# Banded attention on group-normalized rows: 64 in place of 48 of the statistics' tiles summed by transposes, and 98 more narrow filler products on TensorE

## The chip, the cores and the metric

The kernel runs on the eight cores of one Trainium2 chip (trn2), each core with its own program counter and its own copy of the inputs, with no exchange between cores. The metric is the device time in microseconds (us) of the slowest core. A profiled execution lists, for each core, its span (first to last instruction) and the mean granted clock of TensorE as a share of full speed.

## What is computed

The input `x` is 2 images of 128 rows of 256 tokens with 256 channels. The output is `x` plus an attention over each row, of the group-normalized `x`:

```python
def _gn(v, G=32, eps=1e-5):                      # mean and variance over a whole image
    g = v.reshape(B_, H_, W_, G, C_ // G)
    m = jnp.mean(g, axis=(1, 2, 4), keepdims=True)
    s = jnp.var(g, axis=(1, 2, 4), keepdims=True)
    return ((g - m) / jnp.sqrt(s + eps)).reshape(v.shape)

qkv = x2 @ w_in.T + b_in                         # x2: 256 rows of 256 tokens
scores = einsum('bhid,bhjd->bhij', q, k) / sqrt(D)      # 4 heads of 64 channels
scores = where(abs(i - j) <= 16, scores, -inf)
out = einsum('bhij,bhjd->bhid', softmax(scores), v)
y = out @ w_out.T + b_out
x = x + y
```

Each image belongs to four cores. A core does the attention of 32 rows of its own, but the mean and variance of a group run over the whole image, so each core reads its whole image once (its own 64 token tiles of 128 tokens, and the other 192) for the statistics alone.

## The kernel before

There are two stages. In the **first**, SP's queue loads the image into a ring of three slots in SBUF (`stat_ring`, 4 MB a slot), and three engines take statistics of what has landed. In the **second**, from `project_first` on, 16 pairs of rows go through projection, scores, softmax, weighing and output projection, which keep TensorE (PE in the profile) busy to the end; the change touches none of it.

The 256 tiles of the first stage come in three forms:

- Two units of 32 tiles are the core's own (`own_units`). PE also transposes them (L453), for the second stage.
- Three more units of 32 tiles and, in the kernel before, three of 16 (`TAIL`, units 5, 6 and 7) are *lane statistics*: VectorE (DVE) runs `bn_stats` on each group of 8 channels (`take_stats`, L1025), ScalarE (ACT) takes 8 or 6 of the 32 groups off it with two passes each (`sum_stats`, L768), GpSimd (POOL) makes deviations of the means (`deviations`, L966 and L970), and PE adds all up over the lanes with three products a unit (`meet_stats`).
- The last tiles are *quads* of four tiles, 512 KB each, 12 of them. PE transposes a quad into two PSUM banks (`turn_quad`, 8 transposes, L497), so that channels lie on lanes. Each bank (a half) is then one long `bn_stats` on DVE (`take_half`, L1033), or, for the second half of every other quad (`BY_ACT`), two passes on ACT (`sum_turned_half`, L783). Four banks are in use, so a half waits until the half four before it has been read.

The order of work is written out by hand, per engine. SP issues one load after another and waits only for a free slot; a slot is free when DVE and ACT are done with the unit that was in it. On PE the order is: the own tiles, then `meet_stats` of all units but the last two, then a run of filler products, then the quads with the last two `meet_stats` between them:

```python
            for u in range(len(UNITS) - 2):
                if u == own_units + 1:
                    pe.wait_ge(warm_made, 1)
                    keep_warm(EVEN_UP, width=D)
                meet_stats(u)
            keep_warm(WARM_BEFORE)
```

`keep_warm` issues products whose result nobody reads, of 64 columns (narrow, `width=D`) or 512 (wide). After the last quad, `finish` on DVE forms mean, variance and scale with small products on PE between (`meet_turned`, `meet_rest`), and then the first projection starts. `LATE_QUADS`, the last two quads, are met apart so that only they lie behind the last load. The loads of weights and mask stand behind the quads in SP's queue.

Of the kernel before, what the change touches and what calls it, by code (L numbers as in the profile page):

```python
# [22 lines left out]
TOGETHER = 2  # L23
SLOTS = 3
WHOLE = 32
TAIL = (16, 16, 16)

QUADS = 12
BY_ACT = (1, 3, 5, 7, 9)
LATE_QUADS = 2  # L30

HELP = {32: 8, 16: 6}

WARM_END, EVEN_UP, WARM_BEFORE = 3, 15, 12


def constants(seq, channels):
# [13 lines left out]


def banded_attention(nc, x_own, x_rest, w_in_t, w_out_t, b_in_c, b_out_r, mask_d, unit_mine_d, _, out):

    OWN, SEQ, C = x_own.shape
    REST = x_rest.shape[0]
    D = C // HEADS
# [16 lines left out]
    own_units = OWN * SEQ // P // WHOLE  # L74
    rest_units = (REST * SEQ // P - sum(TAIL) - TT * QUADS) // WHOLE
    UNITS = [WHOLE] * (own_units + rest_units) + list(TAIL)
    assert (sum(UNITS) + TT * QUADS) * P == (OWN + REST) * SEQ and own_units <= SLOTS
    assert (sum(TAIL) + TT * QUADS) % WHOLE == 0 and BY_ACT == tuple(range(1, QUADS - LATE_QUADS, 2))
    COUNT = (OWN + REST) * SEQ * GS
# [24 lines left out]
    with ExitStack() as ctx:  # L104
        def sb(name, shape, dt=F32):
            return ctx.enter_context(nc.sbuf_tensor(name, shape, dt))
# [4 lines left out]
        def sem(name):  # L111
            return ctx.enter_context(nc.semaphore(name))
# [30 lines left out]

        lane_turned = sb("lane_turned", [P, KH, QUADS, 2, 3])
        moved_turned = sb("moved_turned", [P, 2, KH, QUADS, 2])
        sum_turned = sb("sum_turned", [P, 2, len(BY_ACT)])
        same_group = sb("same_group", [P, HG, GS])
# [59 lines left out]
        ps_first = ps_o[:, 0, 0:GROUPS]  # L207
        ps_turned = ps_o[:, 0, 0:2 * KH * QUADS * 2].rearrange("p (s k q e) -> p s k q e", s=2, k=KH, e=2)
        ps_sums = ps_o[:, 1, 0:2 * 2 * GROUPS].rearrange("p (s g e) -> p s g e", s=2, e=2)
# [7 lines left out]
        stat_in = [sem(f"stat_in{i}") for i in range(SLOTS)]  # L217
        small_in = [sem(f"small_in{i}") for i in range(len(TAIL))]
        quad_in = [sem(f"quad_in{i}") for i in range(QUADS)]
# [121 lines left out]
        def summed_before(piece):  # L341

            return sum(helped.stop - helped.start for _, helped in map(groups_of, range(own_units, piece)))

        def is_act(q, k):

            return k == KH - 1 and q in BY_ACT

# [85 lines left out]
        def _(pe):  # L434
            def mm(o, l, r, start=True, stop=True):
                return pe.matmul(o, l, r, start=start, stop=stop)  # L436

            def keep_warm(n, place=ps_warm, width=RING):

                for _ in range(n):  # L440
                    mm(place[:, 0:width], wo_hi[:, 0, 0:P], wo_hi[:].rearrange("p k c -> p (k c)")[:, 0:width])
# [22 lines left out]
            def meet_stats(piece):  # L464

                u = piece
                gs, helped = groups_of(piece)
                end = piece == len(UNITS) - 1
                if piece >= own_units:

                    pe.wait_ge(lane_summed, 2 * summed_before(piece + 1))
                    mm(ps_sums[:, :, helped, 0], share_one[:], lane_sum[:, :, u - own_units, helped],
                       start=False, stop=False)

                pe.wait_ge(stat_taken, piece + 1)
                mm(ps_sums[:, 1, gs], share_one[:], lane_stat[:, u, gs, :, 2], start=False, stop=False)

                pe.wait_ge(squares_made, piece + 1)
                last = mm(ps_sums[:, :, gs], shares[UNITS[u]][:], lane_moved[:, :, u, gs], start=False, stop=end)
                if end:  # L480
                    last.then_inc(lanes_met, 1)

            def turn_quad(q):

                pe.wait_ge(quad_in[q], 16)
                for k in range(KH):
                    half = KH * q + k
                    before = half - 2 * KH
                    if before >= 0 and is_act(*HALVES[before]):

                        pe.wait_ge(turned_summed, 2 * (BY_ACT.index(before // KH) + 1))
                    elif before >= 0:
# [21 lines left out]
            def meet_rest():  # L514

                pe.wait_ge(turned_summed, 2 * len(BY_ACT))
                mm(ps_turned[:, :, KH - 1, 0:len(BY_ACT), 0], one_group, sum_turned[:], start=False, stop=False)

# [186 lines left out]
                "p (s k q e) -> p s k q e", s=2, k=KH, e=2), stop=False)  # L705
            pe.wait_ge(x_kept, PAIRS * KH)
            for u in range(len(UNITS) - 2):
                if u == own_units + 1:
                    pe.wait_ge(warm_made, 1)
                    keep_warm(EVEN_UP, width=D)  # L710
                meet_stats(u)
            keep_warm(WARM_BEFORE)
            pe.wait_ge(groups_set, 2)
# [34 lines left out]
        def _(act):  # L748
# [7 lines left out]
            def sum_stats(piece):  # L756

                u = piece
                _, helped = groups_of(piece)
                act.wait_ge(*piece_in(piece))  # L760
                for g in range(helped.start, helped.stop):
                    first = GS * g
                    for n, function in enumerate((ACT.Identity, ACT.Square)):

                        done = 2 * (summed_before(piece) + g - helped.start) + n
                        if done >= 3:
                            act.wait_ge(lane_summed, done - 2)
                        act.activation(trash(done)[:, 0:UNITS[u] * GS].rearrange("p (j c) -> p j c", c=GS),  # L768
                                       slot(piece)[:, :, first:first + GS], function, bias=minus_first[:, g:g + 1],
                                       accum_out=lane_sum[:, n, u - own_units, g:g + 1]).then_inc(lane_summed, 1)  # L770
# [543 lines left out]
```

## Time and profile before

| what | us |
|---|---|
| median of 3 runs (lowest to highest) | 371.38 (371.0 to 372.04) |
| the profiled execution's own time | 372.81 |
| its span, slowest core (core 1) | 371.3 |
| spans of all eight cores | 369.2 to 371.3 |
| PE busy / DVE busy / ACT busy | 311.0 / 275.7 / 202.7 |

The profiled execution took 1.5 us more than its longest span, and 1.4 us more than the median of the runs without a profile. Its times are counted from the first instruction of a core. A busy PE is a row of overlapping products, so the share of busy time says little there; the clock row and what ends a wait say more.

### The profile page before, as it was taken

How to read it: one execution, taken by the hardware profiler on the slowest of the kernel's cores; microseconds unless marked ns; L12 is line 12 of the kernel's file. 1: busy time of each engine (PE TensorE's matmuls, PEld its weight loads, DVE VectorE, ACT ScalarE, POOL GpSimd, SP SyncE). 2: the span in 40 equal slices, each digit the busy share in tenths (PEclk: the TensorE clock that was granted, in tenths of full speed). 3: DMA queues.
4: the chain of work that ended last, by engine and by line, in shares of the span. 5: the costliest groups of instructions: out<-in, count | busy, mean ns of one | idle time of the engine just before them, and what ended most of it. 6: DMA issues, size and time to landing. Idle time of an engine off the chain costs nothing.

```text
span 371.3 us, 11063 instructions; the slowest of 8 cores (369.2 to 371.3 us)
## 1 busy us (share of the span) xinstructions
PE 311.0 (84%) x4370; PEld 265.6 (72%) x4370; DVE 275.7 (74%) x522; ACT 202.7 (55%) x425; POOL 144.1 (39%) x111
## 2 busy tenths in 40 slices
PE   0086635137979999999999999999999999999997
PEld 0074434125967778988889888898888988889886
DVE  0097668599777898877686876868768687788895
ACT  0099999698437556365362643626346173460660
POOL 1010010010013997827447283562936639253011
PEclk9999975556798999999999999999999999999999
DMA  7999999999980310404133040441404314061006
GB/s 188 324 342 362 342 332 346 316 331 333 333 264 19 101 58 2 104 14 116 45 72 98 20 116 25 93 90 28 115 4 114 77 42 114 3 171 56 7 4 171
DMA packets 23075, 52.82 MB, mean 142 GB/s; under 512 B 1136, under 2 KB 18288, under 8 KB 22256
## 3 DMA queue, kind: packets, MB, share of 16 engines
q1 hardware_dynamic: 23024, 52.12, 46.8%
q8 instruction: 35, 0.57, 0.7%
q14 instruction: 16, 0.13, 0.2%
HBM read 43.72 MB, written 8.39 MB: 140 GB/s over the span
## 4 chain that ended last, share of the span: by engine, by line
PE 64%; DMA 16%; issue 8%; DVE 5%; SPq 3%; ACT 3%; DVEq 0%; ACTq 0%
PE ring L436 44%; DMA stat_ring<-in_x_rest 11%; PE ps_y L436 11%; PE ps_o L436 8%; DMA unit_mine<-in_unit 5%; SPq L387 3%; PE ring L453 1%; ACT x_raw L752 1%; ACT w_lo L768 1%; DVE prob L1208 1%; DVE v_sb L1169 1%; DVE total L1204 1%; DVE probT L1215 0%; DVE peak L1133 0%; DVE score L1128 0%
## 5 line engine op out<-in xcount | busy, mean ns | idle before, releaser
L436 PE MATMUL ring<-xT,w_hi 128*128 128x512 f32 x384 | 122.5, 403 | 0.2 <-DVE v_sb L1169 0.2
L436 PEld LDWEIGHTS ring<-xT,w_hi 128*128 128x128 f32 x384 | 70.1, 189 | 20.9 <-issue 4.8
L1025 DVE BATCH_NORM_STATS2 lane_stat<-stat_ring 128x6 f32<-128x256 f32 (+1 forms) x214 | 60.1, 365 | 33.0 <-DMA stat_ring<-in_x_own 20.3
L436 PE MATMUL ring<-xT,w_lo 128*128 128x512 f32 x192 | 75.0, 397 | 0.0
L956 POOL TENSOR_TENSOR xT<-x_centred,xT 128x1024 fp32r<-128x1024 f32 x15 | 35.9, 2396 | 79.7 <-ACT xT L793 79.1
L848 ACT ACTIVATE oT<-ps_o 128x1024 fp32r<-128x1024 f32 x14 | 14.4, 1028 | 81.3 <-PE ps_o L436 81.3
L952 POOL TENSOR_SCALAR x_centred<-x_raw,neg_mean 128x512 f32<-128x512 f32 x30 | 54.7, 1830 | 5.6 <-DVE xT L1099 5.6
L819 ACT ACTIVATE q_apart<-ring,bq 64x512 f32<-64x512 f32 x62 | 42.1, 681 | 2.1 <-PE ring L436 1.4
L453 PE MATMUL ring<-unit_mine,stat_ring 128*128 128x128 f32 x128 | 20.9, 301 | 25.9 <-DMA unit_mine<-in_unit 18.8
L436 PE MATMUL ps_y<-wo_hi,oT 128*128 128x256 f32 x224 | 42.6, 282 | 0.0
L436 PEld LDWEIGHTS ring<-xT,w_lo 128*128 128x128 f32 x192 | 36.1, 188 | 8.8 <-issue 0.3
L768 ACT ACTIVATE w_lo<-stat_ring,minus_first 128x256 fp32r<-128x256 f32 (+1 forms) x84 | 37.4, 447 | 5.3 <-DMA stat_ring<-in_x_rest 5.1
L943 POOL TENSOR_TENSOR x_raw<-x_raw,b_out 128x1024 f32<-128x1024 f32 x16 | 38.3, 2398 | 4.5 <-DMA x_raw<-in_x_own 4.4
L453 PEld LDWEIGHTS ring<-unit_mine,stat_ring 128*128 128x128 f32 x128 | 15.5, 155 | 31.0 <-issue 31.0
L436 PEld LDWEIGHTS ps_y<-wo_hi,oT 128*128 128x128 f32 x224 | 35.6, 189 | 0.7
L793 ACT ACTIVATE xT<-x_raw,neg_mean 128x512 fp32r<-128x512 f32 x32 | 21.4, 715 | 25.4 <-PE ring L436 25.4
L436 PE MATMUL ring<-k_sb,q_apart 128*64 128x64 f32 x1024 | 33.4, 224 | 0.0
L436 PE MATMUL ps_o<-probT,v_sb 32*64 32x64 f32 (+1 forms) x1992 | 32.7, 219 | 0.7 <-DVE probT L1215 0.7
L436 PEld LDWEIGHTS ring<-k_sb,q_apart 128*64 128x64 f32 x1024 | 31.2, 138 | 2.9 <-issue 1.1
L436 PEld LDWEIGHTS ps_o<-probT,v_sb 32*64 32x64 f32 x1992 | 30.5, 133 | 2.2 <-issue 1.2
L436 PE MATMUL ps_y<-wo_lo,oT 128*128 128x256 f32 x112 | 31.7, 283 | 0.0
L1120 DVE TENSOR_TENSOR score<-ring,mask 128x1024 f32<-128x1024 f32 x14 | 17.1, 1223 | 17.1 <-PE ring L436 17.1
(123 smaller groups left out, 449.7 us busy)
## 6 DMA issues: line engine op xcount, KB each, us to landing
stat_ring<-in_x_rest SPq DMA_DIRECT2D x3, 4096.0 KB, 24.3
stat_ring<-in_x_own SPq DMA_DIRECT2D x2, 4096.0 KB, 22.6
x_raw<-in_x_own SPq DMA_DIRECT2D x16, 512.0 KB, 6.3
out<-x_raw SPq DMA_DIRECT2D x13, 512.0 KB
stat_ring<-in_x_rest SPq DMA_DIRECT2D x3, 2048.0 KB, 22.2
stat_ring<-in_x_rest SPq DMA_DIRECT2D x12, 512.0 KB, 22.5
out<-x_raw SPq DMA_DIRECT2D x5, 256.0 KB
w_in<-in_w_in_t SPq DMA_DIRECT2D x1, 512.0 KB, 13.7
```

Of the source, the lines that this page charges most:

```text
L387: sp.dma_start(quad(q), quad_source(q)).then_inc(quad_in[q], 16)
L436: return pe.matmul(o, l, r, start=start, stop=stop)
L453: last = pe.transpose(ring[:, done % (2 * KH), P * j:P * (j + 1)], slot(piece)[:, TT * pair + j, P * k:P * (k + 1)], unit)
L768: act.activation(trash(done)[:, 0:UNITS[u] * GS].rearrange("p (j c) -> p j c", c=GS), slot(piece)[:, :, first:first + GS], function, bias= ...
L793: last = act.activation(xT[:, t % 2, 0, k, HALO:HALO + RING], x_raw[:, t, k], ACT.Identity, bias=neg_mean[:, k:k + 1])
L819: last = act.activation(q_apart[lanes, m, :, e], ring[lanes, QV.start + m].rearrange("p (a b) -> p a b", b=QB), ACT.Identity, bias=bq[lane ...
L848: act.activation(heads_out(t)[:, 0], ps_o[:], ACT.Identity).then_inc(ohi_made, 1)
L943: pool.tensor_tensor(residual_of(t), residual_of(t), b_out[:].unsqueeze(1).broadcast_to([P, TT, C]), ALU.add).then_inc(res_made, 1)
L952: last = pool.tensor_scalar(x_centred[:, k], x_raw[:, t, k], neg_mean[:, k:k + 1], None, ALU.add)
L956: pool.tensor_tensor(xT[:, h, 1, :, tokens], x_centred[:], xT[:, h, 0, :, tokens].bitcast(F32), ALU.subtract).then_inc(xlo_made, 1)
L1025: last = dve.bn_stats(lane_stat[:, u, g].rearrange("p e s -> p (e s)"), slot(piece)[:, :, first:first + GS])
L1120: dve.tensor_tensor(score[:], ring[:, KS].rearrange("p s (a b) -> p (s a) b", b=KB), mask[:].rearrange("p (a b) -> p a b", b=KB), ALU.add) ...
```

## The change

`TAIL` has two units of 16 tiles in place of three, and there are 16 quads in place of 12, so the last 64 tiles instead of 48 are turned. Two of the four new quads give a half to ACT. The narrow fillers stood ahead of the products of unit 3 alone, 15 of them; now 57 stand there and 56 ahead of those of unit 4.

```diff
-TAIL = (16, 16, 16)
-
-QUADS = 12
-BY_ACT = (1, 3, 5, 7, 9)
+TAIL = (16, 16)
+
+QUADS = 16
+BY_ACT = (1, 3, 5, 7, 9, 11, 13)
 LATE_QUADS = 2
...
-WARM_END, EVEN_UP, WARM_BEFORE = 3, 15, 12
+WARM_END, EVEN_UP, WARM_BEFORE = 3, (57, 56), 12
...
             for u in range(len(UNITS) - 2):
-                if u == own_units + 1:
+                if u > own_units:
                     pe.wait_ge(warm_made, 1)
-                    keep_warm(EVEN_UP, width=D)
+                    keep_warm(EVEN_UP[u - own_units - 1], width=D)
                 meet_stats(u)
```

How this moves the instructions is shown for three places. The first is PE between the products of unit 2 and the wide fillers (`ps_y<-wo_hi` is a filler, with its columns and count; `lane_sum`, `lane_stat` and `lane_moved` are the three products of one unit):

```order
-L436 MATMUL ps_y<-wo_hi 128x64 x15
+L436 MATMUL ps_y<-wo_hi 128x64 x57
 L436 MATMUL ps_o<-lane_sum,share_one 128x2x8
 L436 MATMUL ps_o<-lane_stat,share_one 128x48
 L436 MATMUL ps_o<-lane_moved,share 128x2x48
+L436 MATMUL ps_y<-wo_hi 128x64 x56
 L436 MATMUL ps_o<-lane_sum,share_one 128x2x8
 L436 MATMUL ps_o<-lane_stat,share_one 128x48
 L436 MATMUL ps_o<-lane_moved,share 128x2x48
-L436 MATMUL ps_o<-lane_sum,share_one 128x2x6
-L436 MATMUL ps_o<-lane_stat,share_one 128x52
-L436 MATMUL ps_o<-lane_moved,share 128x2x52
```

Both runs of narrow fillers now stand ahead of products that wait for statistics, and one unit's products are gone from here. The second place is PE in the quads, where a quad is 8 transposes (`ring<-unit_mine,stat_ring`); the first 16 of them, quads 0 and 1, are ahead of this piece in both:

```order
-L497 MATMUL ring<-unit_mine,stat_ring 128x128 x32
+L497 MATMUL ring<-unit_mine,stat_ring 128x128 x48
 L436 MATMUL ps_o<-lane_sum,share_one 128x2x6
 L436 MATMUL ps_o<-lane_stat,share_one 128x52
 L436 MATMUL ps_o<-lane_moved,share 128x2x52
-L497 MATMUL ring<-unit_mine,stat_ring 128x128 x48
+L497 MATMUL ring<-unit_mine,stat_ring 128x128 x64
```

The products of the last unit now stand behind 8 quads in place of 6, and 8 quads in place of 6 follow. The third place is DVE from the last lane statistics to the last half (`lane_stat` is a group of a unit, `lane_turned` a half of a quad):

```order
-L1025 BN_STATS lane_stat<-stat_ring 128x6 x102
-L1033 BN_STATS lane_turned<-ring 128x6 x11
+L1025 BN_STATS lane_stat<-stat_ring 128x6 x76
+L1033 BN_STATS lane_turned<-ring 128x6 x14
 L1039 TENSOR_TENSOR sum_parts<-ps_o,unit_mine 128x128
 L1044 TENSOR_REDUCE sums_lanes<-sum_parts 128x4
-L1033 BN_STATS lane_turned<-ring 128x6 x8
+L1033 BN_STATS lane_turned<-ring 128x6 x11
```

DVE loses 26 short statistics of the unit that is gone and gains 6 long ones. On SP one load of 2 MB is gone and four of 512 KB are added, at the same place in its order.

## Rows read from the trace of the kernel before

**Rows 1.** Spans and mean granted clock, by core.
```profile
core 0: 371.1 us, clock 0.945
core 1: 371.3 us, clock 0.935
core 5: 369.3 us, clock 0.949
```
**Rows 2.** The page: DMA share in tenths, 40 slices of 9.28 us; then one DMA queue.
```profile
DMA  7999999999980310404133040441404314061006
...
q8 instruction: 35, 0.57, 0.7%
```
**Rows 3.** Chain of waits of core 1, 76 to 112 us: start, us, what.
```profile
79.49 6.74 SPq L387
...
89.40 19.25 DMA stat_ring<-in_x_rest
...
108.89 0.64 PE ring L497 x4
```
**Rows 4.** Timeline of PE, core 1: start, us, instructions [idle before <-releaser].
```profile
58.06 0.58 PE L436 MATMUL ps_o<-lane_sum,share_one 128*128 128x16 f32 x2 [5.60 <-ACT w_lo L768]
...
59.33 3.39 PE L436 MATMUL ps_y<-wo_hi 128*128 128x64 f32 x15
...
77.42 0.58 PE L436 MATMUL ps_o<-lane_sum,share_one 128*128 128x16 f32 x2 [9.41 <-ACT w_lo L768]
...
83.64 4.94 PE L436 MATMUL ps_y<-wo_hi 128*128 128x512 f32 x12
...
92.48 1.94 PE L497 MATMUL ring<-unit_mine,stat_ring 128*128 128x128 f32 x8 [0.58 <-DMA stat_ring<-in_x_rest]
...
108.89 1.06 PE L497 MATMUL ring<-unit_mine,stat_ring 128*128 128x128 f32 x8 [0.92 <-DMA stat_ring<-in_x_rest]
```
**Rows 5.** Timeline of PE, core 0, narrow fillers and last quad.
```profile
60.05 3.39 PE L436 MATMUL ps_y<-wo_hi 128*128 128x64 f32 x15
...
108.79 1.06 PE L497 MATMUL ring<-unit_mine,stat_ring 128*128 128x128 f32 x8 [0.56 <-DVE lane_turned L1033]
```
**Rows 6.** Timeline of PE, core 5, last quad.
```profile
106.55 1.06 PE L497 MATMUL ring<-unit_mine,stat_ring 128*128 128x128 f32 x8 [1.02 <-DVE lane_turned L1033]
```
**Rows 7.** Groups by form, core 1, 50 to 112 us: count, busy us, mean ns.
```profile
L436 PE MATMUL ps_y<-wo_hi 128*128 128x64 f32 x15 | 3.4, 401 | 0.0
```
**Rows 8.** Stretches of core 1: busy time of engines, PEclk, DMA share, GB/s.
```profile
63.00:66.00 3.00, 0.00 (x0) 0.00 (x0) 1.88 (x8) 3.00 (x13) 0.55 (x2) 0.50 0.99 322
...
96.00:98.00 2.00, 2.00 (x11) 2.00 (x10) 1.22 (x2) 0.02 (x1) 0.00 (x0) 0.50 0.97 332
98.00:100.00 2.00, 1.97 (x18) 1.73 (x16) 1.68 (x4) 1.25 (x3) 0.00 (x0) 0.98 1.01 340
20.00:46.00 26.00, 19.12 (x120) 13.89 (x118) 20.81 (x64) 26.00 (x30) 0.00 (x0) 1.00 1.03 348
```
**Rows 9.** Stretches of core 4 around its narrow fillers, same columns.
```profile
58.20:62.40 4.20, 4.20 (x20) 4.20 (x21) 4.20 (x14) 4.20 (x17) 0.00 (x0) 0.50 1.03 343
62.40:66.40 4.00, 0.45 (x3) 0.31 (x2) 2.23 (x9) 4.00 (x18) 0.55 (x2) 0.50 1.00 340
```
**Rows 10.** Timeline of PE, core 2: wide fillers, and quads without a wait.
```profile
83.77 5.19 PE L436 MATMUL ps_y<-wo_hi 128*128 128x512 f32 x12
...
94.56 4.58 PE L497 MATMUL ring<-unit_mine,stat_ring 128*128 128x128 f32 x32 [1.18 <-DVE lane_turned L1033]
```
**Rows 11.** Timeline of PE, core 4, wide fillers.
```profile
83.42 4.12 PE L436 MATMUL ps_y<-wo_hi 128*128 128x512 f32 x12
```
**Rows 12.** Timeline of DVE, core 1: units 6 and 7, then halves.
```profile
82.68 5.12 DVE L1025 BATCH_NORM_STATS2 lane_stat<-stat_ring 128x6 f32<-128x128 f32 x26 [0.46 <-DMA stat_ring<-in_x_rest]
88.66 5.12 DVE L1025 BATCH_NORM_STATS2 lane_stat<-stat_ring 128x6 f32<-128x128 f32 x26 [0.85 <-DMA stat_ring<-in_x_rest]
93.68 1.89 DVE L1033 BATCH_NORM_STATS2 lane_turned<-ring 128x6 f32<-128x512 f32 x3
```

## The prediction

> **What bounds the kernel now.** I read the spans of the cores first, then the DMA share over the span, then the chain of waits between the load stage and the first projection, then PE's order of time around it. The spans say that cores 0 and 1 set the metric, 2 us behind core 5 [rows 1]. The DMA share is full from the second slice to the eleventh, so the load stage, about 109 us, is bound by transfers and not by an engine [rows 2]. The chain agrees: the last quad was issued at 89.40, landed 19.25 later, at 108.65, and PE began its transposes at 108.89 [rows 3]. From there the rest is a constant: the last quad's transposes start at 108.89 on core 1, at 108.79 on core 0 and at 106.55 on core 5 [rows 4 to 6], and these cores end 262.4, 262.3 and 262.8 us later [rows 1]. So the time is the landing of the last quad on the slowest core, plus 0.2, plus 262.4, as long as PE, DVE and ACT have caught up by then. The change can do three things to that sum: move the landing, make an engine late for the last quad, or alter what comes behind it.
>
> **The loads.** The bytes are the same. A unit of 16 tiles (2 MB) took 5.98 us, from 82.68 to 88.66, when DVE begins the next one [rows 12]; the 12 quads (6 MB) took 19.99, from 88.66 to 108.65 [rows 12, 3], which is 6.66 for 2 MB. Four quads in place of a unit could so cost 0.7 us, if the difference were due to the size of the load; but the DMA rate is alike before and in the quads, 322 GB/s at 63 to 66, 332 and 340 at 96 to 100 [rows 8], so I take 0, with 0.7 as an upper end. SP's queue is blocked for 6.74 us while the quads pile up behind one another [rows 3], and with four more small loads it is blocked longer; but a quad issued at 89.40 lands at 108.65, so a delay of many microseconds at the issue reaches nothing, and weights and mask stay behind the same bytes. PE gets 196 instructions for the fillers and some 50 more for the quads. The instruction queue brings 35 pieces in 0.7% of 16 engines' span, that is 1.2 us apiece on one engine [rows 2]; one more of these could delay one engine's part of a quad by 1.2 us, at most. I take 0.
>
> **The fillers make PE late; by how much?** 15 narrow products take 3.39 us, of which the last has 0.40 [rows 4, 7], so they start every 0.213 us (2.99 by 14). The granted clock is 0.50 there, the lower level, 1.2 GHz; on core 4 PE is busy without a gap from 58.20 to 62.40 and the clock still stands at 0.50 in the 4 us behind [rows 9]. So narrow products don't raise it, and I price all 113 at the low pace. On core 1: start at 59.33 as before [rows 4]; 57 by 0.213 is 12.2, to 71.5; the three products of unit 3 take 1.27, as those of unit 2 did from 58.06 to 59.33 [rows 4], to 72.8; 56 by 0.213 is 11.9, to 84.7; unit 4's products, whose inputs were ready at 77.42 before [rows 4], to 86.0. Nobody waits for these sums before the last unit is met. Then the 12 wide fillers, which took 4.94 on core 1, 5.19 on core 2 and 4.12 on core 4, by when the clock rose among them [rows 4, 10, 11]: PE reaches quad 0 at 90.1 to 91.2, say 90.9. Core 0 starts its narrow products 0.72 later [rows 5]: 91.6.
>
> **Does that reach the end?** Quad 0 of the new order is the first quarter of what unit 7 was, so it lands near 84.2 (82.68 and a quarter of 5.98 [rows 12]), and four or five quads wait when PE arrives. Quads that have landed go through at the pace of core 2, 32 transposes in 4.58 us, 1.145 a quad at full clock [rows 10]; there the banks set the pace, as PE alone needs 1.06 for 8 transposes that wait for nothing [rows 4]. 16 quads are 18.3 us, and the two units' products between them fit into the gaps of that pace, at up to 0.3 in all. Core 1 is through at 109.2 (up to 109.8), core 0 at 109.9 (up to 110.4). Bound by the landing, it would be 108.89 and 1.06, 109.95, on core 1 and 109.85 on core 0 [rows 4, 5]. So core 1 stays where it is, and core 0 is late by 0 to 0.5. The other cores, whose last quads land some 2 us earlier [rows 6], lose that lead: through at about 109.5 instead of 107.6 on core 5, they end near 371.
>
> **The unit that goes.** DVE sheds 5.12 us [rows 12] and gains 6 halves of about 0.6 (three in 1.89 [rows 12]), 3.6; it is free at 87.8 and then waits for PE. ACT sheds 12 short passes and gains four long ones, POOL two small operations; all lies beside the loads. The longer constants at the start lie beside the first load. Behind the last quad nothing is added: two late quads as before. I take 0 for all of it; the cover is the loads, and without it the balance would be DVE's gain of 1.5 us.
>
> **The sum.** Against the profiled execution, 372.81, of which 371.3 is the span: 0 for the loads (0 to +1.2), 0 for the unit, 0 to +0.5 for core 0, of which I take 0.1. The profiled time stands 1.4 above the median of the runs, which is 371.38; so 371.5. About 0.3%, 1.1 us, is what a measurement of this kernel can tell from no change.
>
> **Rivals.**
> *The low clock reaches into the quads (slower).* If the clock has not risen when PE begins the quads, or falls among the first, a quad costs more: 8 transposes took 1.94 at the low clock against 1.06 [rows 4], so the dense pace is near 8 by 0.213, 1.71, against 1.145: 0.56 more a quad. Core 1 has 0.7 to spare, core 0 none: from the first or second such quad on, each adds 0.56 to the time. Three to six make +1.0 to +2.7, 372.4 to 374.1. For it: PE no longer has the slack that hid two such spells before. Against it: in the old order the wide fillers were followed by a wait for a load, in the new one quads stand ready, and core 1's clock went from 0.50 to 0.98 in the middle of dense transposes [rows 8].
>
> *Transposes don't hold the clock at all.* On core 1 PEclk is 1.00 from 20 to 46 us while PE does nothing but transposes, and it rose to 0.98 among the quads [rows 8]. The Trainium skill, TensorE: Matmul & The Clock Gate, Part 4, says that the full clock doesn't engage for transposes, since they don't count as a busy TensorE; the trace disagrees. As a mechanism here: all 16 quads at 1.71 are 27.4 us from 90.9, to 118.3, 8.3 past the landing, 379.8.
>
> *The narrow products raise the clock after all.* 12 us of them in a row is more than the 3.4 seen. Their pace would be half (an estimate, from the two levels), PE would be at quad 0 before it lands, and the end stays with the landing: 371.4.
>
> *The last load lands later.* By the bounds above, up to +1.2: 371.7 to 372.6.
>
> *Faster.* Cores 0 and 1 land 2 us behind the others; if that were chance or cured by the even work, they would gain up to 2 us from the landing. But PE's backlog ends at 109.2 to 109.9 on every core by then, so the gain stops at 0.7, 370.7, unless the narrow products are quick as well; with both, 369.4.
>
> **Numbers.** The forecast has 0.55, the quick narrow products 0.12, the later load 0.08 (0.05 of it within 0.3%), the low clock in the quads 0.15, transposes that don't hold the clock 0.02, faster by over 0.3% 0.08. So faster 0.08, same 0.72, slower 0.20. For the range I go to 370.4 below, which takes in the smaller gains, and to 373.3 above, the middle of the low-clock case and beyond the later load.
>
> **What would show it.** Right: narrow products at 0.213 with PEclk 0.50 until about 86; quad 0 begun near 91 with quads waiting; PE's waits in the quads then on DVE and ACT and not on a load, until about quad 14; the spans of the eight cores within 1 us of each other, where they were 2 apart; the last quad landing near 108.6 on the slowest core and 262.4 behind its transposes. Wrong: narrow products every 0.11 (the clock rose early); quads at 1.7 (the low-clock case); PE through quads after 110.5; or a last landing that has moved by over 1 us.

## The result, and the profile after

The changed kernel took 374.51 us (median of 5 runs, 373.32 to 375.24) against 371.38 beside it: 1.0067 of the time before, 95% interval 1.0045 to 1.0089. A second look (e14 below) gave 1.0046 (1.0030 to 1.0062). So it is 1.7 to 2.5 us slower, and the forecast of 371.5 with its range of 370.4 to 373.3 was wrong.

The spans of the changed kernel's profiled execution, 373.61 us, which answer to [rows 1]:

```profile
core 0: 371.3 us, clock 0.945
core 1: 370.1 us, clock 0.944
core 2: 372.1 us, clock 0.945
...
core 5: 372.0 us, clock 0.945
```

The two executions with a profile hide most of the difference: the longest spans are 372.1 and 371.3. The execution of before in [rows 1] stood high among its own runs. Over 23 runs of before, beside the first experiments, the longest span was 370.1 on average and the mean of the eight cores 369.2; over the 5 runs of the changed kernel they were 372.8 and 371.1. So a core lost 1.9 us on average, and the slowest of eight 2.7. Beside e14, with both kernels on one chip, these losses were 1.4 and 1.5.

PE of core 2 in the load stage of the changed kernel (timeline: start, us, instructions [idle before <-releaser]), to be laid beside [rows 4, 10]:

```profile
59.23 12.35 PE L436 MATMUL ps_y<-wo_hi 128*128 128x64 f32 x57
...
72.67 12.13 PE L436 MATMUL ps_y<-wo_hi 128*128 128x64 f32 x56
...
85.89 4.63 PE L436 MATMUL ps_y<-wo_hi 128*128 128x512 f32 x12
90.36 1.91 PE L497 MATMUL ring<-unit_mine,stat_ring 128*128 128x128 f32 x16
...
96.35 1.94 PE L497 MATMUL ring<-unit_mine,stat_ring 128*128 128x128 f32 x16 [0.22 <-ACT w_lo L783]
...
103.18 2.42 PE L497 MATMUL ring<-unit_mine,stat_ring 128*128 128x128 f32 x20 [0.55 <-DVE lane_turned L1033]
105.98 1.94 PE L497 MATMUL ring<-unit_mine,stat_ring 128*128 128x128 f32 x16 [0.38 <-ACT w_lo L783]
108.36 0.63 PE L497 MATMUL ring<-unit_mine,stat_ring 128*128 128x128 f32 x4 [0.43 <-ACT w_lo L783]
```

The fillers and the start of the quads are where the forecast put them. The last three rows are the ones to look at: over the last five quads PE waits for DVE and ACT to read a bank, and not for a load, down to the last half of the last quad. Before, the last quad waited for its load [rows 3, 4] on core 1. Here the backlog lasts to the end. It also stretches the last quad itself: with a wait of 0.43 between its halves its eight transposes took 1.66 us, where a last quad that waits for its load takes 1.06 [rows 4 to 6].

The clock in the same stretch (windows of core 2: length, busy time of PE, PEld, DVE, ACT, POOL, PEclk, DMA share, GB/s):

```profile
86.00:88.00 2.00, 2.00 (x6) 1.61 (x6) 0.94 (x5) 0.21 (x2) 0.58 (x2) 0.50 1.00 336
88.00:90.00 2.00, 2.00 (x7) 1.54 (x7) 0.00 (x0) 0.00 (x0) 0.00 (x0) 0.65 0.99 356
90.00:92.00 2.00, 2.00 (x19) 1.87 (x18) 0.94 (x2) 0.00 (x0) 0.00 (x0) 1.00 0.99 317
...
104.00:106.00 2.00, 1.62 (x16) 1.34 (x14) 2.00 (x5) 1.45 (x4) 0.00 (x0) 1.00 0.88 249
```

The clock rose among the wide fillers and stayed up in the quads. The second difference lies behind the load stage, in the waits of PE on core 2 from 112 us on (engine, what waited, releaser: us in total, times, longest):

```profile
PE ring L436 <- issue: 1.8, 2, 1.1
```

"issue" is time for which the profile shows no releaser. No core of before has such a row of over 0.3 us; of the changed kernel's cores 0, 2, 4 and 5 have one. This is the first of the two on core 2, in the timeline of PE:

```profile
173.51 0.63 PE L436 MATMUL ring<-xT,w_hi 128*128 128x512 f32 x2
174.83 0.39 PE L436 MATMUL ring<-xT,w_lo 128*128 128x512 f32 x1 [0.69 <-issue]
```

And these are the two DMA queues of that core from 172 to 174 us (packets, MB, share of 16 engines):

```profile
q1 hardware_dynamic: 62, 0.06, 9.3%
q8 instruction: 1, 0.02, 3.0%
```

q8 brings the instructions. Its one packet took 0.98 us and in the trace lies from 172.5 to 173.5; PE goes on at 174.83. All such gaps of over 0.3 us on these four cores end 1.3 to 1.6 us behind such a packet. Each pass of the second stage stores 512 KB and loads 512 KB. In the kernel before, the packet of this pass on core 2 began at 169.7, between the two bursts; in the changed kernel it began at 172.5, behind both.

### The profile page after: what moved, and what is told of

The parts are those of the page before. It is cut to its first block, busy times and chain, and to the rows that moved or that the text cites. A ratio compares the mean times of both kernels' runs of the same rounds, so it can differ in the third digit from the quotient of the medians.

```text
span 372.1 us, 11282 instructions; the slowest of 8 cores (368.8 to 372.1 us)
## 1 busy us (share of the span) xinstructions
PE 328.7 (88%) x4494; PEld 284.3 (76%) x4494; DVE 273.6 (74%) x502; ACT 201.1 (54%) x409; POOL 143.4 (39%) x109
## 4 chain that ended last, share of the span: by engine, by line
PE 73%; issue 10%; DVE 6%; ACT 6%; DMA 5%; DVEq 0%; SPq 0%; ACTq 0%
PE ring L436 42%; PE ps_y L436 17%; PE ps_o L436 10%; DMA unit_mine<-in_unit 5%; PE ring L497 2%; PE ring L453 2%; ACT x_raw L752 2%; ACT w_lo L768 1%; ACT q_apart L819 1%; DVE lane_turned L1033 1%; DVE prob L1208 1%; ACT w_lo L783 1%; ACT k_sb L809 1%; DVE total L1204 1%; DVE v_sb L1169 0%
## 5 line engine op out<-in xcount | busy, mean ns | idle before, releaser
L1025 DVE BATCH_NORM_STATS2 lane_stat<-stat_ring 128x6 f32<-128x256 f32 (+1 forms) x188 | 54.9, 374 | 31.4 <-DMA stat_ring<-in_x_own 20.5
L436 PE MATMUL ps_y<-wo_hi,oT 128*128 128x256 f32 x224 | 41.6, 279 | 0.0
L453 PEld LDWEIGHTS ring<-unit_mine,stat_ring 128*128 128x128 f32 x128 | 16.4, 159 | 30.1 <-issue 30.1
L768 ACT ACTIVATE w_lo<-stat_ring,minus_first 128x256 fp32r<-128x256 f32 (+1 forms) x72 | 32.8, 462 | 3.0 <-DMA stat_ring<-in_x_rest 2.8
```

What stands on the lines that cost most here:

```text
L453: last = pe.transpose(ring[:, done % (2 * KH), P * j:P * (j + 1)], slot(piece)[:, TT * pair + j, P * k:P * (k + 1)], unit)
L1025: last = dve.bn_stats(lane_stat[:, u, g].rearrange("p e s -> p (e s)"), slot(piece)[:, :, first:first + GS])
```

## The experiments

Two theories were put against each other first. **Stream**: PE takes its instructions in pieces, and the change moves where the borders between the pieces fall against the bursts of the second stage (a *burst* is the store or the load of a pass, 512 KB). **Evenness or backlog**: the load stage itself, with PE late, costs the time. The Trainium skill, Runtime: NRT & Kernel Launch, Instruction fetch mechanics, says that an engine's stream is refilled in blocks of 16 KiB, 256 instructions, by a DMA queue of its own, and that crossing a border is mostly hidden. The 16 KB agree (36 packets are 0.59 MB); that it is mostly hidden does not hold at every position here, as e8 shows.

Most kernels below are moved along the stream by a *pad*: n products on PE, two instructions each, ahead of its first wait, in time in which it otherwise idles. Nobody reads the result.

```diff
             pe.wait_ge(consts_set, CONSTS)
+            for _ in range(n):
+                mm(ps_warm[0:QB, 0:HALO], pad_by[:, 0:QB], pad_by[:, 0:HALO])
+            pe.wait_ge(first_in, 16)
             for piece in range(own_units):
                 turn_own(piece)
```

`pad_by` is a tile that POOL writes once at the start. In e3 and e4 the pad's products were 128 columns of weights by 64 of data; in e5 to e11 and e16 32 by 16.

**e1, the quads without the fillers.**

```diff
-WARM_END, EVEN_UP, WARM_BEFORE = 3, (57, 56), 12
+WARM_END, EVEN_UP, WARM_BEFORE = 3, (15, 0), 12
```

> The changed kernel (16 quads, two small units) with the narrow fillers of the kernel before, 15 and none in place of 57 and 56. Backlog theory (the 98 fillers bring PE to the quads at 90 to 91 us, and 16 quads at 1.145 us then end at 107.6 to 109.8, behind the landing): PE is at quad 0 when it lands, near 83; the last transposes begin within 1.1 us of the last landing, and the time is that of the kernel before, 371.4 (370.9 to 372.0). Theory of the instruction stream (PE's program is 258 instructions longer, and its later fetches fall behind bursts of loads and stores): this one is 62 longer, so waits of PE for its own instructions in the second stage may be there or not, and where they are the time is up to 2 us above 371.4 even with no backlog.

383.38 us, 1.0308 (1.0285 to 1.0330). PE met each last quad as it landed, so the load stage had lost its backlog, yet the kernel was 12 us slower. Waits of core 0 behind 112 us:

```profile
PE ps_o L436 <- issue: 10.7, 12, 1.9
```

**e2, the fillers without the quads** (the kernel before with 57 and 56 fillers).

> The kernel before (12 quads, three small units) with the 57 and 56 narrow fillers ahead of the products of units 3 and 4. Backlog theory: PE begins quad 0 at 91 to 93 instead of 88 to 90, 12 quads at 1.145 end at 105 to 107, which is at or ahead of the landing, so 371.4 to 372.0. Theory of the instruction stream: PE's program is 196 instructions longer; waits for instructions in the second stage of 0.5 to 1 us on several cores would give 372.5 to 374.

372.23 us, 1.0017 (1.0001 to 1.0033). With 12 quads PE had caught up by the last ones.

**e3, the kernel before with a pad of 129.**

> The kernel before, and 129 narrow products (258 instructions) on PE in the first 18 us, in which it has nothing to do; their result is not read. PE's instruction stream is as long ahead of the second stage as in the changed kernel, and nothing else differs. Backlog theory and the theory that evened cores collide in their bursts: no change, 371.4 (370.9 to 372.0), with no gaps of PE beyond those of before after 140 us. Theory of the instruction stream: gaps of 0.3 to 1.1 us on several cores near 174 us and later, 60 us behind the first projection, and 372.5 to 373.5.

378.01 us, 1.0170 (1.0151 to 1.0190), for a reason that was not expected: the pad took 27.7 us in place of half, the own tiles were late, and the whole load stage with them (last landings at 112 to 114). The second stage had no "issue" wait. As a test of the stream's length it was spoilt, and e16 took its place.

**e4, the changed kernel with a pad of 63** (126 more instructions).

> The changed kernel and 63 narrow products (126 instructions) on PE in the first 18 us, where it has nothing to do; their result is not read. That moves the second stage by half a fetch of 256 instructions against the changed kernel's. Backlog theory alone: 374.5 as the changed kernel. Theory of the instruction stream: the gaps near 174 us move or go, the backlog stays: 372.0 to 373.0, and the ends of the eight cores are then 261.4 behind their last transposes. Theory of evened cores that collide: 374.5, with gaps at the bursts as before.

372.81 us, 1.0027 (1.0013 to 1.0041). The backlog is that of the changed kernel. The "issue" waits near 174 us were gone; of those over 0.3 us two were left, of 0.44 on cores 0 and 4, near 138.

**e5, e1 with a pad of 97.**

> The first experiment (16 quads, narrow fillers 15 and none; 383.4) and 97 products of 16 columns (194 instructions) on PE in its idle time before 18 us, whose result is not read. PE's program is then 256 instructions longer than that of the kernel before, one fetch, so that the fetches' borders lie where they lie there. Theory of the instruction stream: the 10 us of gaps in the second stage go, and with no backlog the time is that of the kernel before, 371.0 to 372.2. Theory that the quads or the missing fillers themselves cost: 381 to 384, as without the pad.

372.56 us, 1.0019 (1.0000 to 1.0039). 194 instructions that do nothing took 10.8 us off e1. Four cores keep "issue" waits, 0.6 to 2.1 us in all on a core.

**e6, the changed kernel with a pad of 8, and e7, with one of 120.**

> The changed kernel and 8 products of 16 columns (16 instructions) on PE before 18 us, whose result is not read. Theory of the instruction stream: the borders of the fetches move from where the changed kernel's stand a quarter of the way to where those of the first experiment stand, so more waits than in the changed kernel: 375.5 to 379. Theory of evened cores that collide: 374.5, unchanged.

> The changed kernel and 120 products of 16 columns (240 instructions) on PE before 18 us, whose result is not read: the borders of the fetches stand 16 instructions on the other side. Theory of the instruction stream: the waits near 174 us and later go, the backlog stays, 372.3 to 373.3. Theory of evened cores that collide: 374.5, unchanged.

e6: 380.77 us, 1.0241 (1.0212 to 1.0270), more than was expected. Eight unread products cost 6 us. Waits of core 2:

```profile
PE ring L437 <- issue: 8.4, 11, 1.5
```

e7: 373.73 us, 1.0048 (1.0029 to 1.0067), also above what was expected. The waits near 174 are gone, but three cores have one of 0.9 near 139, and the pad made the own tiles late on core 2 (their last transposes begin at 47.8 us, against 45.3 to 46.6 in the changed kernel), which has the longest backlog of its eight.

**e8, the kernel before with a pad of 31**, which gives it e1's position.

> The kernel before and 31 products of 16 columns (62 instructions) on PE before 18 us, whose result is not read; nothing else differs. Theory of the instruction stream: the borders stand where those of the first experiment stand, PE waits 0.5 to 1.1 us in each of the passes of the second stage, and the time is 380 to 384. Any other theory: 371.5.

383.74 us, 1.0320 (1.0290 to 1.0349). Nothing of the change is in it, its load stage is that of before, and it is as slow as e1. Core 2: the waits, two rows of PE's timeline, and the queue's row from 169.8 to 171.6 us.

```profile
PE ps_o L437 <- issue: 10.0, 13, 1.6
```
```profile
170.10 1.96 PE L437 MATMUL ps_o<-probT,v_sb 32*64 32x64 f32 x117
173.03 0.44 PE L437 MATMUL ps_o<-probT,v_sb 32*64 32x64 f32 x11 [0.97 <-issue]
```
```profile
q1 hardware_dynamic: 474, 0.48, 88.3%
q8 instruction: 1, 0.02, 5.7%
```

The packet now shares the engines with a burst (88.3%) and takes 1.64 us; PE runs dry 117 instructions into the weighing, in nearly every pass. This settles that the stream's position alone can cost 12 us. It does not yet say how much of the changed kernel's 2 it costs.

**e9, e1 with a pad of 98** (the changed kernel's length to the instruction), **e10, with one of 33, e11, the kernel before with one of 64, and e12, the changed kernel with 36 and 35 fillers.**

> The changed kernel with 15 narrow fillers, as before, and 98 small unread products on PE in the idle time ahead of the first load: PE's stream of instructions is as long as the changed kernel's (258 more than before), but PE has no backlog at the quads. Theory (two terms: backlog 1.3, waits for instructions 1.7): the first goes, the second stays, so about 373.2, last transposes about 1 us behind the last landing, 262 to 263.5 from there to the end on some cores. Rival (the backlog costs nothing, all of it is the stream's position): 374.5. Rival (the fillers are all of it): 371.6.

> As the last one with 33 small products, so that the stream is 128 instructions longer than before (half a piece). Theory: neither backlog nor waits, 371.3 to 372.0, the same as before, and so the 16 quads gain nothing in themselves. Rival (16 quads cost something in themselves): 372.8 or more. Rival (16 quads gain, hidden by the other two terms): under 370.9.

> The kernel before with 64 small unread products in the idle time ahead of the first load (128 instructions more, half a piece). Theory: the products cost nothing in themselves and this position has no waits, so 371.65 within 0.5, where 31 of them gave 383.7. Rival (the products themselves, or the position of the code in memory, cost): well above 373.

> The changed kernel with 36 and 35 narrow fillers in place of 57 and 56, nothing else: PE is at quad 0 about 9 us earlier, near 82, so there is no backlog, and the stream is 174 instructions longer than before, between two positions (128 and 196) that had few waits. Theory: 371.3 to 372.3, last transposes 1 us behind the last landing, 261 to 262.5 from there to the end. Rival (an even load on PE itself costs or 16 quads do): 372.8 or more.

In order 1.0014 (0.9998 to 1.0030), 1.0020 (0.9998 to 1.0043), 1.0023 (1.0006 to 1.0039) and 1.0009 (0.9993 to 1.0026); 372.75, 373.12, 372.99 and 372.92 us, on a chip on which the kernel before took 372.4, so that the ratios are what to hold against the expectations. e9 came out below what two separate terms gave it, and e11 above: half a piece further is not quite free. The quads in themselves, without backlog, gain nothing. e12 has waits of 0.4 to 0.8 us near 137 on seven cores.

**e13, the changed kernel with fillers of 16 columns** in place of 64, and **e14, the changed kernel again.**

```diff
-                    keep_warm(EVEN_UP[u - own_units - 1], width=D)
+                    keep_warm(EVEN_UP[u - own_units - 1], width=HALO)
```

> The changed kernel with its 113 narrow fillers 16 columns wide in place of 64, nothing else: the same instructions in the same order at the same places of the stream, only shorter, so that PE reaches quad 0 some 8 us or more earlier and has no backlog. Theory A (two separate terms): the backlog's 1.3 goes, the waits for instructions stay as in the changed kernel: 1.3 less than the changed kernel on the same chip. Theory B (the backlog also decides whether the waits come, since it moves the first projection against the transfers of the load stage's end): both go, 2 us less or more, within 0.6 of the kernel before. Rival C (the backlog costs nothing, the waits are all): within 0.4 of the changed kernel.

> The changed kernel itself, beside the one with thin fillers on the same chip: 1.005 to 1.009 of the kernel before, with waits of 0.3 to 1.1 in the second stage on about half of the cores, each 1.3 to 1.5 behind the end of a 16 KB packet of the instruction queue. If these waits fall on other cores or in other passes than in the first profile, then they are a matter of a few tenths in the transfers' timing and not of the core.

373.75 us, 1.0056 (1.0036 to 1.0076), and 373.43 us, 1.0046 (1.0030 to 1.0062). e13 could not tell its theories apart, since the backlog stayed: the thin fillers are as slow as the others (PE of core 2).

```profile
58.59 12.31 PE L436 MATMUL ps_y<-wo_hi 128*128 128x16 f32 x57
```

In e14 the waits fell on cores 1, 3, 6 and 7, in the first look on 0, 2, 4 and 5: they are a matter of tenths of a microsecond, not of a core.

**e15, the fillers with 32 columns of weights and 16 of data, and e16, the kernel before with a pad of 129 small products.**

```diff
-                    keep_warm(EVEN_UP[u - own_units - 1], width=D)
+                    for _ in range(EVEN_UP[u - own_units - 1]):
+                        mm(ps_warm[0:QB, 0:HALO], wo_hi[:, 0, 0:QB], wo_hi[:, 0, 0:HALO])
```

> The changed kernel with its 113 narrow fillers made with 32 columns of weights and 16 of data in place of 128 and 64, nothing else: 16 columns of data alone left their pace at 0.213, so the pace is that of the weights, and 32 columns of weights should bring it to 0.08 or less. The stream keeps every instruction and its place; PE reaches quad 0 near 82, so there is no backlog. Theory A (two separate terms): 1.3 less than the changed kernel, about 1.0035 of the kernel before. Theory B (the backlog also brings a part of the waits): within 0.6 of the kernel before, 1.000 to 1.002. Rival C (the waits are all): 1.0045 to 1.007, as the changed kernel.

> The kernel before with 129 small unread products in the idle time ahead of the first load, so that its stream is as long as the changed kernel's (258 more), this time with products small enough to be done before the own tiles land. Theory: a whole piece and 2 instructions more, no backlog: 1.000 to 1.002 of the kernel before, with at most a few waits as in the kernel of 15 fillers and 98 small products. Rival (the waits come from the longer stream wherever the backlog is): 1.004 to 1.007.

e15: 372.32 us, 1.0011 (0.9990 to 1.0031). This is the run that isolates the backlog: every instruction stands where the changed kernel has it, only the fillers are short. The ratio lies in the range of the theory by which the backlog brings a part of the waits, but the waits did not go with it. PE of core 2:

```profile
59.15 3.29 PE L436 MATMUL ps_y<-wo_hi 128*32 128x16 f32 x57
...
78.12 4.23 PE L436 MATMUL ps_y<-wo_hi 128*128 128x512 f32 x12
82.19 1.04 PE L497 MATMUL ring<-unit_mine,stat_ring 128*128 128x128 f32 x8
...
105.02 1.06 PE L497 MATMUL ring<-unit_mine,stat_ring 128*128 128x128 f32 x8 [0.83 <-DMA stat_ring<-in_x_rest]
106.82 1.07 PE L497 MATMUL ring<-unit_mine,stat_ring 128*128 128x128 f32 x8 [0.73 <-DMA stat_ring<-in_x_rest]
```

The last quads wait for their loads again. The waits for instructions are still there on four cores, 0.5 us a core on the mean of eight, as in e14. On core 0:

```profile
PE ring L436 <- issue: 1.5, 1, 1.5
```

e16: 371.12 us, 0.9979 (0.9957 to 1.0002), with no such wait on any core. The longer stream is not what costs in itself.

All profiled executions in one table. "Stream" is the number of PE's recorded instructions ahead of the first projection and its remainder by 256; "late" is how far the start of the last quad's transposes lies behind its landing, "last quad" how long these transposes take, and "tail" runs from their start to the end of the core. "Waits" is the sum of a core's "issue" waits of over 0.3 us behind 112 us. All are means over eight cores of one execution.

| kernel | quads | stream | late, us | last quad, us | tail, us | waits, us | ratio |
|---|---|---|---|---|---|---|---|
| before | 12 | 751, 239 | 0.2 | 1.1 | 262.5 | 0 | 1 |
| e16, before padded | 12 | 1009, 241 | 0.2 | 1.2 | 262.7 | 0 | 0.9979 |
| e3, before padded | 12 | 1009, 241 | 0.2 | 1.1 | 262.5 | 0 | 1.0170 |
| changed | 16 | 1009, 241 | 1.1 | 1.7 | 263.4 | 0.6 | 1.0067 |
| changed, e14 | 16 | 1009, 241 | 1.4 | 1.6 | 263.4 | 0.5 | 1.0046 |
| e13, thin fillers | 16 | 1009, 241 | 1.6 | 1.7 | 263.4 | 0.5 | 1.0056 |
| e15, short fillers | 16 | 1009, 241 | 0.2 | 1.1 | 263.0 | 0.5 | 1.0011 |
| e9, few fillers | 16 | 1009, 241 | 0.2 | 1.1 | 262.6 | 0.4 | 1.0014 |
| e5, few fillers | 16 | 1007, 239 | 0.3 | 1.1 | 262.9 | 0.7 | 1.0019 |
| e6, changed | 16 | 1025, 1 | 1.5 | 1.6 | 270.7 | 7.5 | 1.0241 |
| e1 / e8 | 16 / 12 | 813, 45 | 0.2 | 1.1 | 272.7 / 272.6 | 7.9 / 7.5 | 1.031 / 1.032 |
| e10 / e11 | 16 / 12 | 879, 111 | 0.4 / 0.2 | 1.2 / 1.1 | 262.8 / 263.0 | 0 / 0.1 | 1.002 / 1.002 |
| e4, changed | 16 | 1135, 111 | 1.0 | 1.6 | 263.2 | 0.1 | 1.0027 |
| e12, 71 fillers | 16 | 925, 157 | 0.2 | 1.1 | 263.7 | 0.5 | 1.0009 |
| e2, fillers alone | 12 | 948, 180 | 0.2 | 1.1 | 263.0 | 0.1 | 1.0017 |
| e7, changed | 16 | 1249, 225 | 1.5 | 1.7 | 263.3 | 0.4 | 1.0048 |

## Why the prediction was wrong

**Right steps.** The narrow fillers kept 0.213 each at a granted clock of 0.50, 113 of them (12.35 and 12.13 on core 2); PE began the quads at 89 to 91 on all cores, forecast 90.9 to 91.6; the dense pace of 1.145 brought it through 16 quads in 18.6 us (90.36 to 108.99 on core 2) where 18.3 and up to 0.3 had been forecast; the waits there were on DVE and ACT. Transposes held the full clock (1.00 from 104 to 106, with little else on PE), so the low-clock rivals didn't occur, and the sentence of the Trainium skill, TensorE: Matmul & The Clock Gate, Part 4, is not borne out here either. The last landing didn't move later: 105.5 to 107.5 on the eight cores. Two of the signs named for a right forecast failed: the eight spans lay 3.3 us apart (368.8 to 372.1), and the slowest core landed at 107.5 and not near 108.6.

**The step that failed: the backlog's term, "0 to +0.5 for core 0, of which I take 0.1".** The mechanism was right, its size was not, because of the reference. It set PE's end, 109.2 to 109.9, against the landing of cores 0 and 1, 108.65, in one execution that stood 1.4 above the median; then it took these 1.4 off at the end. But most of the 1.4 *is* the late landing of those two cores: that execution's longest span is 371.3, where 370.1 is the average. By the same sum backwards (span less 262.5 and 0.2, an estimate), the slowest core of an average run lands near 107.4 and a mean core, with a span of 369.2, near 106.5. Bound by the landing they are through at about 108.7 and 107.8 (0.2 and 1.06 later), so a PE that is through at 109.2 to 109.9 is late by 0.5 to 1.2 on the slowest core and by 1.4 to 2.1 on a mean one, and not by 0 to 0.5 on one core of eight. The prediction even says that the other cores "lose that lead". Measured: the last transposes began 1.1 and 1.4 behind the landing as means, up to 2.3 on a core, where 0.2 is the least, and ended 1.4 and 1.7 later behind it than before (2.7 and 3.0 against 1.3). And e15, which takes the lateness away and leaves the waits, falls from 1.0046 in e14 on the same chip, and from 1.0067 in the first look, down to 1.0011, that is by 1.3 to 2.1 us. The positions of e1 and e6 aside, the kernels with 16 quads lie at 1.0009 to 1.0020 without the backlog and at 1.0027 to 1.0067 with it. This is the larger part of the loss.

**A second one: "Behind the last quad nothing is added".** 262.4 was taken for a constant. It is one only as long as PE's instructions arrive. The prediction had looked at the instruction queue, and priced one more piece as a delay to a load, 1.2 at most, but not what a late piece costs PE itself. Tails are 0.9 longer on average than before, 2 on the worst core (264.7 against 262.5). But 0.6 of the 0.9 is the last quad's own transposes (1.7 against 1.1), which is the backlog again; behind their end about 0.3 is added on average in both looks, and what is added lies on the cores with waits, up to 1.8 a core in the first look. What of this reaches the time is less certain: e15, which still has such waits, is 0.4 slower than before with an interval that holds 0, and e4, which has the backlog nearly without the waits, 1.0. So 0.4 to 0.7 is the estimate (e15's 0.4, and the 1.7 of e14 less the 1.0 of e4), and the split of the 1.7 to 2.5 into backlog and waits is not settled better than that.

What brings these waits stays open. The backlog doesn't: e15 has as much of them without it. The 258 instructions more don't by themselves either: they move the borders by one whole piece and two instructions, and e16, as long, has no such wait. What the table does show is that at this place of the stream (remainders 239 and 241) none of the three executions with 12 quads has one over 0.3 us on any core, and each of the six with 16 quads has them on three or four cores. Why the quads should matter there was not tested.

The side that the forecast weighed most, the clock, was the one on which nothing happened; none of the rivals was the mechanism that came.

## What to carry to other kernels

Work out a backlog against the landing of a run at the median, not against the slowest core of one profiled execution; if a core's lateness explains why that execution stands high, it can't also be the slack that hides something. And before an edit that only adds or drops instructions is judged, look at where the borders of the instruction stream fall: here 31 unread products in idle time cost 12 us, so a comparison of two kernels with different instruction counts compares their positions as well, and a pad is a cheap control.

## What the hardware showed that was not expected

The position of PE's stream makes up to 12 us of 371 (e8); the packets of 16 KB then come beside or behind the bursts of 512 KB, and PE goes on 1.2 to 1.6 us behind their end. 16 instructions more made 1.0241 of 1.0067 (e6).

A narrow product's pace is set by its weights: with 64 or 16 columns of data it was 0.213 us, with 32 columns of weights in place of 128 about 0.06 (3.29 for 57). The Trainium skill, TensorE: Matmul & The Clock Gate, LDWEIGHTS (loading the stationary operand), says that a weight load takes time by its columns; this agrees.

A PEclk of 1.00 at the very start need not be a level that was granted. The pad of e3, on core 2 (a timeline row, then a window):

```profile
2.49 27.70 PE L437 MATMUL ps_y<-pad_by 128*128 128x64 f32 x129 [2.49 <-POOL moved_turned L984]
```
```profile
5.00:15.00 10.00, 10.00 (x49) 10.00 (x48) 0.00 (x0) 0.00 (x0) 0.00 (x0) 1.00 1.00 300
```

129 products in 27.70 us are 0.214 each, the pace that goes with 0.50 elsewhere, while the row says 1.00. By that pace the clock was low for these 27 us, although the profile shows full speed there; its first record of the clock on this core is at 33.6 us. On core 1 of the kernel before the first record is at 23.0, and the transposes from 20 to 23 went at about the low pace (16 in 3.00 us), so the prediction's 1.00 "from 20 to 46 us" holds from 23 on [rows 8].
